# Edge segments at half rows, and one-hots of eight chunks written by two broadcast operations

### What is the reference?

```python
dst = (6250 * uniform(100000) ** 2.0).astype(int32)   # then sorted; src permuted with it
support = layernorm(x) @ W + b
deg = segment_sum(concat([edge_weight, ones(n)]), concat([dst, arange(n)]))
xs = support * (deg ** -0.5)[:, None]
agg = segment_sum(xs[cols] * vals[:, None], rows)     # rows = src, cols = dst, self edges too
x = x + agg * (deg ** -0.5)[:, None]
x = x + ffn(layernorm(x))     # 2 of 8 experts, gelu, layer norm
```

### Which lines change?

The part done by matrices takes 36 rows, 288 chunks, instead of 34, with segment bounds at half rows; 124 message blocks are left instead of 128. A block spreads 8 chunks instead of 7, in 36 blocks instead of 40. DVE writes the row one-hots of 8 chunks in one operation and their tile one-hots in a second, both with broadcast inputs. ScalarE (ACT) makes the two weighted payloads of each chunk from the tile one-hot, two operations a chunk, in `weighted_units`. The buffers hold 16 chunks instead of 7. The slots kept for one tile now lie side by side. Other hunks carry the same bounds (`a * K` for `a * G`) and move scratch buffers.

```diff
@@ -84,16 +84,16 @@
     PADSRC = DUMMY - 1
     CAP = float(-(-N * 125 // (100 * NX)))
     S4 = 4
-    SEGS = ((0, 13, 3), (13, 18, 2), (18, 22, 1), (22, 25, 1), (25, 28, 1), (28, 30, 1), (30, 32, 1), (32, 34, 1))
+    SEGS = ((0, 26, 3), (26, 37, 2), (37, 45, 1), (45, 52, 1), (52, 58, 1), (58, 63, 1), (63, 68, 1), (68, 72, 1))
     NS = len(SEGS)
-    HQ = SEGS[-1][1]
+    HQ = SEGS[-1][1] * K // G
     HC = HQ * G
     HB = HC // K
     NBC = NB - HB
     NI = NBC // S4
-    PU = 7
+    PU = 8
     BU = 3
-    NBUF = 7
+    NBUF = 16
     RB = 8
     RU = 3
     RS = S4
@@ -105,7 +105,7 @@
     PER = sum(cap for _, _, cap in SEGS)
     cols = [cap * NT for _, _, cap in SEGS]
     coff = [sum(cols[:s]) for s in range(NS)]
-    assert NBC % S4 == 0 and NPB % S4 == 0 and HC % RB == 0 and HC <= RB * RU * (PB0 - RS) and PU * S4 % NBUF == 0
+    assert NBC % S4 == 0 and NPB % S4 == 0 and HC % RB == 0 and HC <= RB * RU * (PB0 - RS) and PU * S4 % NBUF == 0 and NBUF % PU == 0
     XCH = 7
     CT = NT // XCH
     XA = 5
@@ -245,20 +245,21 @@
         kept = Q * G + 4 * HC
         kept_i, kept_lo_i = (part(scratch, kept + n * NC, [NC], i32) for n in range(2))
         kept_w, kept_d, kept_s = (part(scratch, kept + n * NC, [NC]) for n in range(2, 5))
+        kept_at = [sum(cap for _, _, cap in SEGS[:s]) for s in range(NS)]
+        by_tile = lambda v: v.rearrange("p (t c) -> p t c", c=PER)
...
@@ -280,14 +281,19 @@
         chosen = [part(hflat, HC * NT // 2 + RB * NT * n, [NT, RB]) for n in range(2)]
         p_at = HC * NT // 2 + 2 * RB * NT
         assert p_at <= EARLY * CT * D
-        payload = [[part(hflat, p_at + 2 * max(cols) * m, [2, n]) for m in range(NBUF)] for n in cols]
+        most = max(cols)
+        payload = [[part(hflat, 2 * most * m, [2, n]) for m in range(NBUF)] for n in cols]
+        row_at = 2 * most * NBUF
+        onehot_row = part(hflat, row_at, [NBUF, P])
+        onehot_tile = part(hflat, row_at + NBUF * P, [NBUF, most])
+        w_end = row_at + NBUF * (P + most)
         onehot_d = [part(hflat, n * PER * 256, [PER, P]) for n in range(2)]
         onehot_s = [part(hflat, n * PER * 256 + PER * 128, [PER, P]) for n in range(2)]
         aT = [part(hflat, 2 * PER * 256 + NS * P * n, [NS, P]) for n in range(2)]
-        n_at = p_at + 2 * max(cols) * NBUF
+        n_at = max(p_at, w_end, 2 * PER * 256 + 2 * NS * P)
         near = part(hflat, n_at, [NS, D])
         own = [part(hflat, n_at + NS * D + D * n, [D]) for n in range(BU)]
-        assert 2 * PER * 256 + 2 * NS * P <= n_at and n_at + NS * D + BU * D <= NT * D
+        assert n_at + NS * D + BU * D <= NT * D
 
         window = part(arena, 0, [S4 * K, D])
         sums = part(arena, S4 * K * D, [S4 * K, D])
...
@@ -400,10 +407,10 @@
             for t in range(NT - 2, NT):
                 step(t, t % 4)
 
-        seg_of = [next(s for s, (a, b, _) in enumerate(SEGS) if a * G <= c < b * G) for c in range(HC)]
-        first_of = [a * G for a, _, _ in SEGS]
-        ends = [b * G for _, b, _ in SEGS]
-        plain = SEGS[0][1] * G // (PU * S4)
+        seg_of = [next(s for s, (a, b, _) in enumerate(SEGS) if a * K <= c < b * K) for c in range(HC)]
+        first_of = [a * K for a, _, _ in SEGS]
+        ends = [b * K for _, b, _ in SEGS]
+        plain = SEGS[0][1] * K // (PU * S4)
         full = (NT - 1) // BU
         assert full % 2 == 0 and (NT - 1) % BU == 0 and B0 + full + 2 <= NI
 
...
@@ -957,9 +964,23 @@
 
             def packed_out(s):
                 act.wait_ge(s_perm, ends[s])
-                nc.scalar.copy(kept_i[:, coff[s]:coff[s] + cols[s]], bank[4 + s % 4][:, 0:cols[s]])
-                nc.scalar.activation(kept_w[:, coff[s]:coff[s] + cols[s]], bank[4 + s % 4][:, cols[s]:2 * cols[s]], ACT.Copy,
-                                     scale=far[:, 3:4]).then_inc(s_packed, 1)
+                cap = SEGS[s][2]
+                at = slice(kept_at[s], kept_at[s] + cap)
+                nc.scalar.copy(by_tile(kept_i)[:, :, at], bank[4 + s % 4][:, 0:cols[s]].rearrange("p (t c) -> p t c", c=cap))
+                nc.scalar.activation(by_tile(kept_w)[:, :, at], bank[4 + s % 4][:, cols[s]:2 * cols[s]].rearrange("p (t c) -> p t c", c=cap),
+                                     ACT.Copy, scale=far[:, 3:4]).then_inc(s_packed, 1)
+
+            def weighted_units(b, bl):
+                act.wait_ge(s_unit_oh, (b - PB0) + 1)
+                flat_w = wT.rearrange("p q g -> p (q g)")
+                for k in range(min(PU, HC - PU * (bl - PB0))):
+                    c, cl = PU * b + (k - PU * PB0), PU * (bl - PB0) + k
+                    s, m = seg_of[cl], cl % NBUF
+                    cc = slice(c, c + 1) if isinstance(c, int) else bass.ds(c, 1)
+                    wait_from(act, s_perm, c - NBUF + 1)
+                    tile = onehot_tile[:, m, 0:cols[s]]
+                    nc.scalar.activation(payload[s][m][:, 0, :], tile, ACT.Copy, scale=hot[:, 3, cc])
+                    nc.scalar.activation(payload[s][m][:, 1, :], tile, ACT.Copy, scale=flat_w[:, cc]).then_inc(s_unit, 1)
 
             def blocks_out(u, ul):
                 act.wait_ge(s_built, u + 1)
@@ -975,6 +996,8 @@
                     b, bl = S4 * i + n, S4 * like + n
                     if bl == 1:
                         sums_out(0, 0)
+                    if 0 <= bl - PB0 < -(-HC // PU):
+                        weighted_units(b, bl)
                     mix_out(i, n)
                     if bl >= 2:
                         sums_out(b - 1, (n - 1) % S4)
...
@@ -1269,14 +1292,19 @@
             def column(v, k, c):
                 return v[:, k, slice(c, c + 1) if isinstance(c, int) else bass.ds(c, 1)]
 
-            def spread(c, cl):
-
-                s, n = seg_of[cl], cl % NBUF
-                wait_from(dve, s_perm, c - NBUF + 1)
-                nc.vector.tensor_scalar(onehot_row[n], iota[:, :], column(hot, 0, c), None, ALU.is_equal)
-                nc.vector.tensor_scalar(payload[s][n][:, 0, :], iota_b[:, 0:cols[s]], column(hot, 1, c), column(hot, 3, c), ALU.is_equal, ALU.mult)
-                nc.vector.tensor_scalar(payload[s][n][:, 1, :], iota_b[:, 0:cols[s]], column(hot, 1, c),
-                                        hot_w[:, slice(c, c + 1) if isinstance(c, int) else bass.ds(c, 1)], ALU.is_equal, ALU.mult).then_inc(s_unit, 1)
+            def spread(b, bl):
+
+                cl = PU * (bl - PB0)
+                c, m, count = PU * b - PU * PB0, cl % NBUF, min(PU, HC - cl)
+                cc = slice(c, c + count) if isinstance(c, int) else bass.ds(c, count)
+                wait_from(dve, s_perm, c - NBUF + count)
+                nc.vector.tensor_tensor(onehot_row[:, m:m + count, :], iota[:, :].unsqueeze(1).broadcast_to([P, count, P]),
+                                        hot[:, 0, cc].unsqueeze(2).broadcast_to([P, count, P]), ALU.is_equal)
+                wait_from(dve, s_unit, c - NBUF + count)
+                width = max(cols[seg_of[cl + k]] for k in range(count))
+                last = nc.vector.tensor_tensor(onehot_tile[:, m:m + count, 0:width], iota_b[:, 0:width].unsqueeze(1).broadcast_to([P, count, width]),
+                                               hot[:, 1, cc].unsqueeze(2).broadcast_to([P, count, width]), ALU.is_equal)
+                last.then_inc(s_unit_oh, 1)
 
             def onehots(u, ul):
 
...
@@ -1336,8 +1360,8 @@
                     if bl == PB0:
                         dve.wait_ge(s_table, 16 * (XCH + 1 - EARLY))
                     if 0 <= bl - PB0 < NPB:
-                        for k in range(min(PU, HC - PU * (bl - PB0))):
-                            spread(PU * b + (k - PU * PB0), PU * (bl - PB0) + k)
+                        if PU * (bl - PB0) < HC:
+                            spread(b, bl)
                     u, ul = tile_at(i, like, n)
                     if 0 <= ul < NT:
                         onehots(u, ul)
...
@@ -1737,7 +1761,7 @@
                 pe.wait_ge(s_unit, c + 1)
                 if s >= 4 and cl == first_of[s]:
                     pe.wait_ge(s_packed, s - 3)
-                mm(bank[4 + s % 4][:, 0:2 * cols[s]], onehot_row[cl % NBUF], payload[s][cl % NBUF].rearrange("p k n -> p (k n)"),
+                mm(bank[4 + s % 4][:, 0:2 * cols[s]], onehot_row[:, cl % NBUF, :], payload[s][cl % NBUF].rearrange("p k n -> p (k n)"),
                    start=(cl == first_of[s]), stop=(cl == ends[s] - 1), skip_group_check=True).then_inc(s_perm, 1)
 
             def build(u, ul):
```

More of the change, by code:

```diff
@@ L247, in gnn_ffn_kernel @@
         kept_w, kept_d, kept_s = (part(scratch, kept + n * NC, [NC]) for n in range(2, 5))
+        kept_at = [sum(cap for _, _, cap in SEGS[:s]) for s in range(NS)]
+        by_tile = lambda v: v.rearrange("p (t c) -> p t c", c=PER)
         room = kept + 5 * NC
         assert room <= 5 * GP and 9 * GP + 10 * P <= 10496
-        onehot_row = [part(scratch, at, [P]) for at in [9 * GP + P * n for n in range(NBUF)]]
         iota_b = part(scratch, 11806, [148], bf16)
```

(27 more changed lines are left out.)

### Where does the old version spend its time?

How to read it: one execution, slowest core, us unless ns; L and a number is a source line. 1 busy time by engine, 2 the same in 40 slices (tenths; PEclk the granted TensorE clock), 3 DMA queues, 4 the chain that set the end, 5 groups by cost and what they waited for, 6 DMA issues and landing times.

```text
span 1611.0 us, 30173 instructions
## 1 busy us (share of the span) xinstructions
PE 1426.4 (89%) x8179; PEld 1159.3 (72%) x8179; DVE 1378.5 (86%) x4971; ACT 632.1 (39%) x1631; POOL 1064.4 (66%) x842
## 2 busy tenths in 40 slices
PE   5999957789998888899999999999718959999996
PEld 4777736555556666799998888888613439999996
DVE  5888878999999999999999999999406966887776
ACT  6777642222222222333333333333303654455443
POOL 6111138888777888888888888888871204766676
PEclk9999969989999998999999999999868979999998
DMA  9930057776666666777777777777669910000000
GB/s 292 411 155 0 1 176 92 88 113 86 81 82 83 88 90 92 102 103 102 101 104 101 101 106 99 100 109 99 87 69 323 316 59 14 16 23 26 26 26 29
DMA packets 156403, 168.00 MB, mean 104 GB/s; under 512 B 15477, under 2 KB 150306, under 8 KB 156296
## 3 DMA queue, kind: packets, MB, share of 16 engines
q0 software_dynamic: 73728, 67.14, 37.1%
q1 hardware_dynamic: 80704, 97.74, 18.4%
q10 hardware_dynamic: 1864, 1.85, 0.4%
HBM read 60.42 MB, written 106.12 MB: 103 GB/s over the span
## 4 chain that ended last, share of the span: by engine, by line
PE 45%; DVE 14%; DMA 10%; issue 6%; POOL 4%; ACT 1%; SPq 0%; POOLq 0%; DVEq 0%; ACTq 0%
PE bank L1763 9%; DMA sums_d<-arena,rows_to 9%; PE bank L1887 9%; PE bank L1874 8%; PE bank L1730 7%; PE bank L1752 6%; PE bank L1720 3%; POOL sums_d L685 3%; DVE h L1277 3%; DVE h L1278 3%; DVE hT L1276 2%; DVE hT L1242 2%; DMA arena<-sums_d 1%; DVE hT L1247 1%; DVE hT L1239 1%
## 5 line engine op out<-in xcount | busy, mean ns | idle before, releaser
L685 POOL DMA_INDIRECT sums_d<-arena,rows_to x512 | 799.8, 1562 | 190.1 <-issue 110.2
L955 ACT COPY arena<-bank 128x512 f32<-128x512 f32 x256 | 150.1, 586 | 311.7 <-PE bank L1730 276.9
L1730 PE MATMUL bank<-arena,hT 128*128 128x256 f32 x1024 | 262.0, 402 | 7.6 <-DMA arena<-table_d 7.6
L652 POOL TENSOR_TENSOR rstd<-var,half_power 128x1 f32<-128x1 f32 (+2 forms) x87 | 62.8, 723 | 274.2 <-ACT var L884 139.8
L1730 PEld LDWEIGHTS bank<-arena,hT 128*128 128x128 f32 x1024 | 198.5, 203 | 33.9 <-issue 7.9
L1298 DVE TENSOR_SCALAR h<-iota,hT 128x128 f32<-128x128 f32 x539 | 193.2, 358 | 0.0
L1740 PE MATMUL bank<-h,hT 128*128 128x98 f32 (+2 forms) x544 | 155.2, 384 | 28.4 <-DVE h L1278 23.8
L1763 PE MATMUL bank<-h 128*128 128x256 f32 x784 | 178.0, 378 | 0.0
L1297 DVE TENSOR_SCALAR h<-iota,hT 128x128 f32<-128x128 f32 x539 | 176.0, 328 | 0.0
L946 ACT COPY hT<-bank 128x512 f32<-128x512 f32 x128 | 75.1, 586 | 255.5 <-PE bank L1720 253.2
L1720 PEld LDWEIGHTS bank<-hT 128*128 128x128 f32 x1024 | 137.5, 199 | 47.2 <-issue 34.0
(11 more groups left out here) (246 smaller groups left out, 2892.1 us busy)
## 6 DMA issues: line engine op xcount, KB each, us to landing
sums_d<-hT SPq DMA_DIRECT2D x40, 640.0 KB, 11.4
arena<-sums_d SPq DMA_DIRECT2D x96, 256.0 KB, 4.2
arena<-table_d SPq DMA_DIRECT2D x128, 128.0 KB
sums_d<-arena,rows_to POOLq DMA_INDIRECT x512
h<-table_d SPq DMA_DIRECT2D x56, 128.0 KB, 3.0
out_dram<-edge SPq DMA_DIRECT2D x12, 512.0 KB
table_d<-h SPq DMA_DIRECT2D x6, 896.0 KB, 4.2
x<-in_x_dram SPq DMA_DIRECT2D x5, 896.0 KB
```

Source lines behind the costliest of these rows:

```text
L685: pool.indirect_dma_start(out=sums_d[j], out_offset=bass.IndirectOffsetOnAxis(ap=rows_to[:, n, j:j + 1], axis=0), in_=sums[:, n * K + j, : ...
L955: nc.scalar.copy(sums[:, n * K + 2 * c:n * K + 2 * c + 2, :], bank[2 + c][:, :].rearrange("p (k n) -> p k n", n=D)).then_inc(s_sums, 1)
L1730: last = mm(bank[2 + c][:, (j % 2) * D:(j % 2 + 1) * D], mixT[:, n % 2, j, :], window[:, n * K + (j if gathered else 0), :], start=True, s ...
```

### How long did it take before?

| | |
|---|---|
| time, median of 3 runs | 1612.35 us (1612.2 to 1613.25) |
| the profiled execution | 1612.68 us, span 1611.0 us, mean granted PE clock 0.951 |
| busy, PE / PE weight loads | 1426.4 us (89%) / 1159.3 us (72%) |
| busy, DVE | 1378.5 us (86%) |
| busy, ACT | 632.1 us (39%) |
| busy, POOL | 1064.4 us (66%) |
| first and last scatter (L685) start | 239.1 and 1203.5 us |
| first and last pack record (L1740) start | 339.2 and 640.4 us |

### What was expected?

VectorE was taken to bound the spread stage, PE and scatters together the tile stage. Terms -30 - 10 + 4 = -36, rounded to -37 us for the scatters' backlog, gave 1575 us, between 1564 and 1591.

### Did it help?

The kernel now needs 1.6% less time.

The changed kernel takes 1586.79 us (median of 4 runs, 1585.84 to 1589.86), the kernel before 1612.62 us beside it. The ratio is 0.9843, 95% interval 0.9829 to 0.9857: 25.8 us faster. The forecast was 1575 us, with a range of 1564 to 1591.

What follows compares the result with a forecast made beforehand.

Steps and rivals of the forecast that it cites:

- the largest term: Whole kernel: four message blocks out of 128 go, four scatters each, 4 x 7.45 = 30 us, all on the path.
- VectorE was the bound of the stage: Spread stage: VectorE, busy 113.9 of 115 us, sets the pace; its work falls from about 5 to 2.6 us.
- 30 us for four blocks out: Message blocks: four of 128 go, four scatters each, at 7.45 us a block, saving 30 us.
- 10 us from a faster pace: Spread stage: 13 blocks of three-slot segments gain 8 us in all, the few of two slots 2 us more.
- 0.65 us a block: Spread stage: gain each of the 13 blocks of three-slot segments may have, 8 us in all.
- ScalarE "just above the scatters' pace": Spread stage: 16 ScalarE operations, 4.7 us a block, and about 3 us behind them make 7.7 us, costing some 3 us.
- The strongest way to the other side: Spread stage: ScalarE operations cost 0.40 us each, 36 blocks take 312 us, kernel about 1619 us; chance of slower 0.05.
- "Perhaps 1 us" for larger rank tables and the missing spare block: Larger rank tables, and no spare block between packing and the first tile, cost perhaps 1 us together.

Runs made afterwards that it cites:

- the eight kernels: The kernel before, the changed kernel and six variants of the changed kernel, each with one or two edits; times from 1576.7 to 1614.4 us.

### Why was the prediction right, and where a term of it was off?

**The main cause.** The kernel is 25.8 us faster because four message blocks, 16 scatters, are gone from GpSimd's queue. A scatter takes 1.54 us and the next begins 0.30 us later, so 16 make 29.4 us. Against that the spread stage now costs 3.6 us more: the time of scatters beyond 1.54 us (stretch) and in front of them beyond 0.30 us (waiting) came to 18.2 us over blocks 12 to 52, where it was 14.6. Of this only 2.3 us are waiting. With the rows put back to 34 and all else left as changed, the kernel took 1614.4 us, no less than before and 27.6 us more than with 36.

The forecast's centre, 1575 us, was 11.8 us too low. Its terms other than the four blocks should have brought 6 us, and they cost 3.6. The range took that in because it was wide, and because the largest term stood.

**VectorE was the bound of the stage, and the change lifted it: right.** The forecast read this from VectorE's 113.9 busy us of 115. With 36 rows but all one-hots in small VectorE operations, 8 chunks a block took 9.0 us, GpSimd waited 40.1 us in the stage, and the kernel took 1612.2 us. So the four fewer blocks pay only with the relief, and the relief as it is written pays nothing without the fewer blocks.

**30 us for four blocks out: right.** By the scatters' pace it is 29.4 us, and by the kernel with the rows put back 27.6 us.

**10 us from a faster pace in the two-slot and three-slot segments: this is the step that failed.** The forecast let the pace fall to "that of the scatters, at best 7.4 us", and took the length of a scatter as given. (Its 0.65 us a block is also less than the 0.9 us between 8.3 and 7.4; it does not say why.) GpSimd's waiting did fall by 9.1 us, from 11.4 to 2.3. But the stretch of the scatters rose by 12.7 us, from 3.2 to 15.9. A scatter that began inside one of the new VectorE operations of 1.2 to 1.4 us was held until nearly its end, and the blocks of three-slot segments (the widest one-hots, 147 columns, 13 blocks) stayed at 8.3 us. With the broadcasts alone replaced by small operations the stretch fell to 4.4 us. The forecast priced the broadcasts by VectorE's time only and never asked what they do to another engine.

**ScalarE "just above the scatters' pace", 7.7 us and some 3 us lost: the right kind, undersized.** A weighting took 0.31 us from one start to the next (estimate 0.29), and the copies and waits behind the 16 took 3.16 us (estimate 3). The chain is 8.1 us, so 13 such blocks are bound some 5 us higher than forecast. In the changed kernel it costs almost nothing, because the scatters are at 8.3 us already: with half of ScalarE's operations left out the time was 1586.9 us, the same. It is a second bound right under the first. Small VectorE operations alone brought 1585.0 us, no clear gain, at a period of 8.1 us. Only both edits together set free about what was forecast: 1576.7 us at a period of 7.4 to 7.6 us. In that kernel the edge weights are left out, so it shows the size of the two bounds, not a time to be had.

**The strongest way to the other side**, ScalarE operations that cost their whole recorded 0.40 us: did not happen. They are recorded with 0.41 us and follow each other every 0.31 us.

**"Perhaps 1 us" for larger rank tables and the missing spare block: undersized, since the forecast did not price the turn from ranking to spreading.** There ScalarE sat idle 10.4 us, waiting for VectorE's first one-hots, with the message copies queued behind them. In the changed kernel GpSimd waited only 1.2 us for those copies, but its scatters were also stretched by 2.9 us in the same three blocks (13 to 15), part of it ahead of that wait. With small VectorE operations the stretch there was 0.2 us and the wait 3.9 us. Either way the three blocks took 26.2 us, where three at the scatters' pace take 22.2.

### What carries over to other kernels?

Price a move to fewer, longer operations also by what the longer ones hold up: where GpSimd issues indirect transfers at the pace that bounds the kernel, list the durations of those instructions before and after, not only their waits. Two bounds of nearly equal size hide each other: removing one gained nothing, removing the other at most 2 us (not clear of the noise), and removing both 10 us, so run the pair before calling one of them harmless. Work taken from the engine that bounds a stage is worth at most the distance to the next bound; here it paid because whole blocks of the next bound's work were removed with it.

### What did the runs show of the hardware?

A scatter issued by GpSimd that begins while one of the long VectorE one-hot operations runs ends later by what is left of that operation, less 0.08 to 0.13 us. With 1.01 us left it took 0.87 us more, with 0.79 us left 0.66 more, with 0.47 us left 0.34 more. Over the eight kernels this holds for all 77 scatters that began over 0.05 us into such an operation with at least 0.2 us of it left. One that had begun 0.1 to 0.4 us before the operation was not held. It did not hold the operation either: a broadcast that began 0.34 us into a scatter took its usual 1.22 us.

Not every long VectorE operation does this. The comparison of `src` numbers in each message block (`same`) reads one input from PSUM (`bank`) and one from SBUF and takes 0.69 us. A scatter that began 0.30 us into it in the changed kernel took 1.54 us:

```profile
402.76 0.69 DVE L1262 TENSOR_TENSOR hT<-bank,edge 128x512 f32<-128x512 f32 x1 [1.43 <-PE bank L1733]
...
403.06 1.54 POOL L692 DMA_INDIRECT sums_d<-arena,rows_to  x1 [0.30 <-ACT arena L962]
```

Over the eight kernels 160 scatters began inside this operation with 0.24 us or more of it left, and none took over 1.56 us. So the length of the operation alone is not the cause. The input in PSUM is the plainest difference to the one-hot operations, but no run here isolates it.

The Trainium skill, in "SBUF — State Buffer", section "Who interferes with whom", says that a VectorE instruction with two SBUF inputs contends with a GpSimd instruction that reads SBUF. Its section "SBUF: two separate sides" says that whichever of the two starts first has the shared ports for the whole instruction while the other is blocked. The traces agree in that a scatter waits nearly to the end of the broadcast. They do not bear out the other direction: no broadcast of the changed kernel that began inside a scatter took longer than usual. The section "Who interferes with whom" also says that an instruction like `tensor_scalar` can enter a two-port mode, in which it contends. Here one of 1176 elements with one SBUF input, which took 0.84 us where the two-input one took 1.38, held a scatter by 0.25 us; which mode it ran in no run here shows.

The phase matters as much as the length. VectorE waits for an old scatter before it writes `rows_to`, and the broadcasts follow at once, so in nearly every three-slot block the same scatter of the four, once GpSimd was the bound, began about 0.4 us into the second broadcast. In one-slot segments (49 columns a chunk) the second operation is 0.56 us long and is nearly over by then: the stretch was mostly about 0.1 us a block there, though the first broadcast of 1.22 us was the same.
